# Four graph layers on one core: layer norms, their roots and the third pair's edge preparation moved in the written order

## The chip, the cores and the metric

The kernel runs on one core of a Trainium2 chip. The metric is device microseconds (us) of one execution. Before the change three runs took 2626.66, 2628.72 and 2632.7 us; the median is 2628.72 us. The engines named below are TensorE (PE; PEld is its weight load), VectorE (DVE), ScalarE (ACT), GpSimd (POOL) and SyncE (SP, which issues the DMAs).

## The reference

Input is `x` of 8 batches x 1024 nodes x 64 channels and one 1024 x 1024 adjacency matrix of zeros and ones. Four graph layers follow each other, and each is added to its input and normalised over the 64 channels:

```python
x = _layernorm(x + _L0_gnn_ref(x, adj, ...), axis=-1)   # 8 attention heads and an output head
x = _layernorm(x + _L1_gnn_ref(x, adj, ...), axis=-1)   # Chebyshev: x, A x, 2 A (A x) - x, weights per node
x = _layernorm(x + _L2_gnn_ref(x, adj, ...), axis=-1)   # 3 rounds of message passing
x = _layernorm(x + _L3_gnn_ref(x, adj, ...), axis=-1)   # edge attention: softmax over a masked e, then elu

def _layernorm(x, axis=-1, eps=1e-05):
    m = jnp.mean(x, axis=axis, keepdims=True)
    v = jnp.var(x, axis=axis, keepdims=True)
    return (x - m) / jnp.sqrt(v + eps)
```

The change lies in the part that computes the second to fourth layer.

## The kernel before, in words

`attention_stream` computes the first layer and ends at about 1870 us. `late_layers` computes the other three. The batches go in four pairs, numbered 0 to 3; a tile is 128 nodes (8 per batch). All activations of a pair lie in `x_cur`, as 128 partitions x 1024 values.

Time is cut into numbered slots. Each engine's program is one loop over the slots, written out by hand: in each slot an engine does its pieces in the order in which they are written, and waits on semaphores only for what other engines produce. So the order within an engine is fixed, and how far one engine is ahead of another is not.

A period has 22 slots (`SLOTS`). Pair p does its Chebyshev layer in period p (slots 22p to 22p+21: `turn_x`, `first_order`, `turn_first`, `second_order` in the first six, then sixteen `products`, which VectorE adds up in `accumulate`, eight multiply-adds each), its message passing from `passing_start(p)` on (three rounds of five slots: effects, hidden, news), and its edge attention from `edge_start(p)` on. So in period 2, for instance, TensorE interleaves the Chebyshev products of pair 2, the passing of pair 1 and the edge tiles of pair 0. The three layers of three pairs meet at the turn of a period, called hand-over here: pair p leaves the passing at slot 22p+42, and in the same slots pair p+1 leaves the Chebyshev layer. Hand-over of pair 0 is at slots 42 to 47, of pair 1 at 64 to 69, of pair 2 at 86 to 92. Pair 3 leaves the passing at slot 104.

A layer norm is spread over three slots, as `norm_from` says (slot to kind and pair; kind 1 is behind the Chebyshev layer, kind 2 behind the passing, kind 3 behind the edges):

- in its slot, VectorE centres: `centre`, a sum and a multiply-add over 128x1024 (L1127, L1129);
- in the next, ScalarE squares into `tmp` (`square`, L1311) and VectorE reduces (`variance`, L1136, L1138);
- in the one behind, ScalarE takes the root as Ln and Exp (`root`, L1317, L1319) and VectorE scales (`scale`, L1144).

Behind a kind 1 norm GpSimd copies the pair into `la_v` (`set_v`, L1494 to L1501), from which TensorE's `states` transposes (L975) start the passing. Behind a kind 2 norm TensorE transposes the pair for the edges (`turn_edge_x`, L1014, four and four into two banks), ScalarE copies them out (L1379), TensorE forms the values (`edge_values`, L1025), ScalarE copies these out (L1387, L1388), and TensorE forms the scores of the destinations (`edge_scores`, L1032), which VectorE (L1224) and ScalarE (L1393) copy to `dst`. These four stages are given a slot each by `preparing(slot)`, the first at `edge_start(e) + PREPARE`.

The attention tiles of the edges are numbered T: raised by ScalarE (L1412), masked with a maximum by VectorE (L1230), exponentiated by ScalarE (L1418), transposed by TensorE (`turn_tile`, L1042), copied out by ScalarE (L1401) and VectorE (L1238), used in `mixing` (L1054), copied (L1425), turned back (`back`, L1062) and scaled (`take_back`, L1245, L1248). TensorE writes all results other than products and scores into four banks named `la_thin`, in rotation; a bank is written again only once it has been copied out.

## Time and profile before

| | us |
|---|---|
| median of the three runs | 2628.72 |
| the profiled execution | 2628.13 |
| its span, first to last instruction | 2626.3 |
| PE busy | 2540.7 (97%) |
| DVE busy | 2066.1 (79%) |
| ACT busy | 1683.2 (64%) |
| POOL busy | 1171.0 (45%) |

The 1.8 us between the profiled execution's time and its span lie around the first and the last instruction. "Busy" counts the time in which an instruction is in work; PEclk is the granted clock of TensorE as a share of 2.4 GHz, so 0.50 is 1.2 GHz. A row of the timeline merges neighbouring instructions of one line; the square brackets behind it are the idle time of that engine ahead of it, and what ended it.

### The profile page before, as it was taken

What the parts mean: (1) busy time and instruction counts of PE and PEld (TensorE: products, weight loads), DVE (VectorE), ACT (ScalarE), POOL (GpSimd) and SP (SyncE); (2) the same over time, 40 slices, a digit from 0 to 9 for tenths busy, and PEclk for the clock granted to TensorE, in tenths of its full rate; (3) what the DMA queues carried; (4) which work ended last, traced back from release to release, by engine and by line L of the source; (5) the groups of instructions that cost most, each with busy time, mean ns of one, the idle gap of its engine ahead of it and who ended that gap; (6) DMA issues with size and microseconds to landing.
All of it is one profiled execution on the core that took longest, in us unless ns stands there. A gap on an engine that the chain in (4) does not pass through costs nothing. (4 is left out here: it accounts for less than half of the span.)

```text
span 2626.3 us, 37292 instructions
## 1 busy us (share of the span) xinstructions
PE 2540.7 (97%) x13307; PEld 1288.7 (49%) x13307; DVE 2066.1 (79%) x3215; ACT 1683.2 (64%) x3060; POOL 1171.0 (45%) x382
## 2 busy tenths in 40 slices
PE   7999999999999999999999999999999999998886
PEld 4454454454545545545444544445534445544454
DVE  7988888898888988889889889888473546567257
ACT  5777777777777777777777777777201134344466
POOL 5565565566556656656555655555420100100100
PEclk9999999999999999999999999999999999999898
DMA  4000000000000000000000000000100000000000
GB/s 113 9 13 13 9 9 9 13 5 13 13 9 9 9 13 9 9 13 9 13 13 9 13 13 9 13 9 1 28 1 1 0 1 1 5 5 5 5 5 13
DMA packets 106651, 30.47 MB, mean 12 GB/s; under 512 B 96166, under 2 KB 97254, under 8 KB 106470
## 3 DMA queue, kind: packets, MB, share of 16 engines
q1 hardware_dynamic: 106470, 28.08, 5.2%
q8 instruction: 111, 1.82, 0.4%
q14 instruction: 70, 0.57, 0.1%
HBM read 25.70 MB, written 2.36 MB: 11 GB/s over the span
## 5 line engine op out<-in xcount | busy, mean ns | idle before, releaser
L683 POOL TENSOR_SCALAR st_floor_l<-st_tiles 128x1024 bf16<-128x1024 f32 x288 | 1046.1, 3632 | 743.4 <-DVE st_tiles L441 743.4
L568 ACT ACTIVATE turned<-st_turn 128x512 f32<-128x512 f32 x1152 | 595.4, 603 | 407.6 <-PE st_turn L340 407.6
L441 DVE TENSOR_TENSOR st_tiles<-st_S,graph 128x1024 f32<-128x1024 f32 x576 | 681.2, 1215 | 191.6 <-PE st_S L330 191.6
L561 ACT ACTIVATE st_tiles<-st_tiles,st_neg_max 128x1024 f32<-128x1024 f32 x576 | 661.3, 1161 | 26.5 <-DVE st_neg_max L454 26.5
L340 PEld LDWEIGHTS st_turn<-ident,st_tiles 128*128 128x128 f32 x4608 | 493.2, 141 | 255.8 <-issue 151.7
L340 PE MATMUL st_turn<-ident,st_tiles 128*128 128x128 f32 x4608 | 578.1, 278 | 4.2 <-ACT st_tiles L561 3.8
L330 PE MATMUL st_S<-st_x_t,st_q 64*128 64x512 f32 x2048 | 510.3, 617 | 5.8 <-DVE st_tiles L441 4.3
L363 PE MATMUL st_mix<-turned,x_cur 128*64 128x512 f32 x2048 | 492.9, 602 | 0.0
L454 DVE CUSTOM_DVE_ANT_0 st_tiles<-st_tiles,st_floor_l 128x1024 f32<-128x1024 f32 x288 | 352.0, 1222 | 0.0
L454 DVE CUSTOM_DVE_ANT_0 st_tiles<-st_tiles,st_floor_e 128x1024 f32<-128x1024 f32 x288 | 351.6, 1221 | 0.0
L363 PEld LDWEIGHTS st_mix<-turned,x_cur 128*64 128x64 f32 x2048 | 129.5, 136 | 318.8 <-issue 318.5
L1194 DVE SCALAR_TENSOR_TENSOR x_cur<-la_wide,la_emb,x_cur 128x128 f32<-128x128 f32 x512 | 178.7, 350 | 106.3 <-PE la_wide L966 90.1
L330 PEld LDWEIGHTS st_S<-st_x_t,st_q 64*128 64x128 f32 x2048 | 177.3, 186 | 170.9 <-issue 150.4
L446 DVE TENSOR_SCALAR st_floor_e<-st_tiles 128x1024 bf16<-128x1024 f32 x288 | 199.2, 692 | 7.4
L966 PE MATMUL la_wide<-la_w,la_order 64*128 64x512 f32 x768 | 181.0, 605 | 3.6 <-DVE x_cur L1194 3.0
L984 PE MATMUL la_thin<-turned,la_v 128*128 128x512 f32 x384 | 175.1, 610 | 2.0 <-DVE la_v L1209 2.0
L1510 POOL COPY la_odd<-graph 64x512 f32<-64x512 f32 x16 | 13.5, 843 | 302.1 <-ACT graph L1373 301.6
L1361 ACT ACTIVATE la_even<-la_thin 64x512 f32<-64x512 f32 x24 | 14.2, 592 | 176.1 <-PE la_thin L984 176.1
L984 PEld LDWEIGHTS la_thin<-turned,la_v 128*128 128x128 f32 x384 | 72.8, 195 | 97.6 <-issue 93.8
L561 ACT ACTIVATION_READ_ACCUMULATOR st_tiles<-st_tiles,st_neg_max 128x1 f32 x576 | 119.9, 208 | 0.0
L966 PEld LDWEIGHTS la_wide<-la_w,la_order 64*128 64x128 f32 x768 | 69.3, 186 | 91.2 <-issue 77.6
L1494 POOL COPY la_v<-x_cur 128x1024 f32<-128x1024 f32 x4 | 4.1, 1037 | 224.9 <-DVE x_cur L1144 224.9
(176 smaller groups left out, 2107.3 us busy)
## 6 DMA issues: line engine op xcount, KB each, us to landing
st_scale<-st_scratch SPq DMA_DIRECT2D x128, 128.0 KB, 3.4
graph<-in_adj SPq DMA_DIRECT2D x8, 512.0 KB, 7.8
x_cur<-in_x SPq DMA_DIRECT2D x8, 256.0 KB, 4.9
out<-x_cur SPq DMA_DIRECT2D x7, 256.0 KB, 2.6
la_w<-in_L_gnn_weight SPq DMA_DIRECT2D x6, 256.0 KB, 4.3
st_scratch<-st_row_inv SPq DMA_DIRECT2D x64, 4.0 KB
head_w<-in_L_gnn_Wh SPq DMA_DIRECT2D x2, 256.0 KB, 4.2
st_out_w<-in_L_gnn_W_out SPq DMA_DIRECT2D x1, 256.0 KB, 10.6
```

The lines of the kernel that those rows point to most:

```text
L330: last = pe.matmul(S[:, side, at(0, half, HALF)], own, x_t[rows, batch(u) % 2, at(0, half, HALF)], start=True, stop=True)
L340: last = pe.transpose(bank[:, at(0, j, P)], tiles[:, t % RING, at(0, g * TPH + j, P)], k["ident"][:, :])
L363: last = pe.matmul(mix[half * C:(half + 1) * C, :], value, weights_t[:, u % 2, m, at(0, half, HALF)], start=m == 0, stop=m == NT - 1)
L441: dve.tensor_tensor(tiles[:, t % RING, :], S[:, slot, :], k["graph"][:, i, :], ALU.mult).then_inc(taken[slot], 1)
L446: dve.tensor_scalar(floor_e[:, p % 2, :], tiles[:, early(p) % RING, :], 0.0, NEG_HEADS, ALU.is_equal, ALU.mult).then_inc(floor_e_in, 1)
L454: dve.tensor_tensor_reduce(tiles[:, t % RING, :], tiles[:, t % RING, :], floor[:, p % 2, :], -1.0, BIG, ALU.add, ALU.min, neg_max[:, u % 4 ...
L561: act.activation(tiles[:, t % RING, :], tiles[:, t % RING, :], ACT.Exp, bias=neg_max[:, u % 4, i:i + 1], scale=-1.0, accum_out=row_sum[:, ...
L568: act.activation(weights_t[:, u % 2, g * TPH:(g + 1) * TPH, at(0, i, P)], bank.rearrange("p (t n) -> p t n", t=TPH), ACT.Copy).then_inc(fr ...
L683: pool.tensor_scalar(floor_l[:, p % 2, :], tiles[:, late(p) % RING, :], 0.0, NEG_HEADS, ALU.is_equal, ALU.mult).then_inc(floor_l_in, 1)
L966: last = pe.matmul(bank[:, q, :], orders[order][rows, at(0, t, P)], w[rows, order, at(0, d_half, HALF)], start=order == 0, stop=order == O ...
L984: last = pe.matmul(bank, v[:, m, 0:P], graph_t[:, m, at(0, half, HALF)], start=m == 0, stop=m == NT - 1)
L1194: last = dve.scalar_tensor_tensor(out=acc, in0=banks[:, :, at(0, j, C)], scalar=emb[:, t, d:d + 1], in1=acc, op0=ALU.mult, op1=ALU.add)
```

## The change

Five things move; no instruction is added or removed on any engine, and GpSimd's and SyncE's orders stay as they are.

1. The kind 1 norm (behind the Chebyshev layer) is centred in slot 22(p+1) and no longer in slot 22p+21; its square, variance, root and scale follow a slot later too.
2. On ScalarE, from period 1 on, `root` stands ahead of the copies of tiles (L1401), of `take_edge_x`, `take_effects` and `take_x`; it was behind them. `square` stays behind.
3. On VectorE, the variance of a kind 2 norm stands ahead of the slot's `accumulate`; it was behind it.
4. On VectorE, `centre` (not of kind 3) stands ahead of `take_back`.
5. `preparing` gives the third pair (e = 2) the slots 88 to 91 and no longer 90 to 93.

```diff
     def preparing(slot):
         for e in range(PAIRS):
-            if 0 <= slot - edge_start(e) - PREPARE < 4:
-                return e, slot - edge_start(e) - PREPARE
+            first = edge_start(e) + (0 if e == PAIRS - 2 else PREPARE)
+            if 0 <= slot - first < 4:
+                return e, slot - first
         return None, None
...
-    norm_from.update({SLOTS * p + SLOTS - 1: (1, p) for p in range(PAIRS)})
+    norm_from.update({SLOTS * (p + 1): (1, p) for p in range(PAIRS)})
...
+                if starting(slot - 1, 2) is not None:
+                    variance(2, starting(slot - 1, 2))
                 if c is not None and s >= PRODUCTS:
                     accumulate(c, s - PRODUCTS)
...
-                if slot - 1 in norm_from:
+                if slot - 1 in norm_from and starting(slot - 1, 2) is None:
                     variance(*norm_from[slot - 1])
+                if slot in norm_from and starting(slot, 3) is None:
+                    centre(*norm_from[slot])
                 for e, j in edge_steps(slot):
                     if 3 <= j <= TILES + 1 and j % 2 == 1:
                         take_back(QUARTERS * e + j // 2 - 1)
                 if starting(slot, 3) is not None:
                     finish(starting(slot, 3))
-                if slot in norm_from:
-                    centre(*norm_from[slot])
+                    centre(3, starting(slot, 3))
...
                 for e, j in edge_steps(slot):
                     if 0 <= j + 1 < TILES:
                         exponent(TILES * e + j + 1)
+                if period and slot - 2 in norm_from:
+                    root(*norm_from[slot - 2])
...
-                if period:
-                    norms(slot)
+                if period and slot - 1 in norm_from:
+                    square(*norm_from[slot - 1])
```

In the rows of order that follow, a line number of the kernel after is one higher than of the kernel before on TensorE and VectorE; on ScalarE it is 4 higher for square and root and 2 lower for the copies and tile work.

First place: VectorE, slots 42 to 44, the hand-over of pair 0. `la_total` rows with the row behind them are a centring, `la_var` rows a variance, `la_std` a scale, `la_wide` rows the eight multiply-adds of the last products. Before:

```order
L1127 TENSOR_REDUCE la_total<-x_cur 128x16
L1129 SCALAR_TENSOR_TENSOR x_cur<-la_total,x_cur 128x8x128
L1194 SCALAR_TENSOR_TENSOR x_cur<-la_wide,la_emb,x_cur 128x128 x8
L1136 TENSOR_REDUCE la_var<-la_tmp 128x16
L1138 TENSOR_SCALAR la_var<-la_var 128x16
L1127 TENSOR_REDUCE la_total<-x_cur 128x16
L1129 SCALAR_TENSOR_TENSOR x_cur<-la_total,x_cur 128x8x128
L1144 TENSOR_TENSOR x_cur<-x_cur,la_std 128x8x128
L1136 TENSOR_REDUCE la_var<-la_tmp 128x16
L1138 TENSOR_SCALAR la_var<-la_var 128x16
L1144 TENSOR_TENSOR x_cur<-x_cur,la_std 128x8x128
```

After:

```order
L1128 TENSOR_REDUCE la_total<-x_cur 128x16
L1130 SCALAR_TENSOR_TENSOR x_cur<-la_total,x_cur 128x8x128
L1137 TENSOR_REDUCE la_var<-la_tmp 128x16
L1139 TENSOR_SCALAR la_var<-la_var 128x16
L1195 SCALAR_TENSOR_TENSOR x_cur<-la_wide,la_emb,x_cur 128x128 x8
L1145 TENSOR_TENSOR x_cur<-x_cur,la_std 128x8x128
L1128 TENSOR_REDUCE la_total<-x_cur 128x16
L1130 SCALAR_TENSOR_TENSOR x_cur<-la_total,x_cur 128x8x128
L1137 TENSOR_REDUCE la_var<-la_tmp 128x16
L1139 TENSOR_SCALAR la_var<-la_var 128x16
L1145 TENSOR_TENSOR x_cur<-x_cur,la_std 128x8x128
```

The first variance has gone from behind the multiply-adds to in front of them, and the second centring from in front of the first scale to behind it.

Second place: ScalarE, slots 65 to 68, the hand-over of pair 1. `la_tmp` rows are squares, `la_std` rows roots, `turned<-la_thin` the copies of the last tile, `la_order<-la_thin` the copies of the next pair for its Chebyshev layer, `graph<-la_thin` the copies of mixing (128x256) and of the edge transposes (128x512). Before:

```order
L1311 ACTIVATE la_tmp<-x_cur 128x1024
L1425 ACTIVATE graph<-la_thin 128x256
L1401 ACTIVATE turned<-la_thin 128x4x128 x2
L1345 ACTIVATE la_order<-la_thin 128x512 x2
L1311 ACTIVATE la_tmp<-x_cur 128x1024
L1317 ACTIVATE la_std<-la_var 128x16
L1319 ACTIVATE la_std<-la_std 128x16
L1349 ACTIVATE la_order<-la_thin 128x512
L1317 ACTIVATE la_std<-la_var 128x16
L1319 ACTIVATE la_std<-la_std 128x16
```

After:

```order
L1315 ACTIVATE la_tmp<-x_cur 128x1024
L1423 ACTIVATE graph<-la_thin 128x256
L1321 ACTIVATE la_std<-la_var 128x16
L1323 ACTIVATE la_std<-la_std 128x16
L1399 ACTIVATE turned<-la_thin 128x4x128 x2
L1343 ACTIVATE la_order<-la_thin 128x512 x2
L1347 ACTIVATE la_order<-la_thin 128x512
L1315 ACTIVATE la_tmp<-x_cur 128x1024
L1423 ACTIVATE graph<-la_thin 128x256
L1321 ACTIVATE la_std<-la_var 128x16
L1323 ACTIVATE la_std<-la_std 128x16
```

The first root has gone ahead of the copies of the tile and of the next pair; the second square has gone behind the first copy of the first order, and its root behind the copy of a mixing.

Third place: TensorE, slots 88 to 92, the hand-over of pair 2. `ident,x_cur` is `turn_edge_x`, `la_w,graph` is `edge_values`, `graph,la_dst_w` is `edge_scores`, `ident,la_v` is `states`, `turned,la_v` the effects, `dups,graph` a back product, `turned,graph` a mixing. Before:

```order
L1042 MATMUL la_thin<-ident,turned 128x128 x8
L1062 MATMUL la_thin<-dups,graph 128x64 x2
L1054 MATMUL la_thin<-turned,graph 64x256 x8
L1014 MATMUL la_thin<-ident,x_cur 128x128 x8
L975 MATMUL la_thin<-ident,la_v 128x128 x8
L984 MATMUL la_thin<-turned,la_v 128x512 x8
L1062 MATMUL la_thin<-dups,graph 128x64 x2
L1025 MATMUL la_thin<-la_w,graph 128x130 x8
L1032 MATMUL la_wide<-graph,la_dst_w 128x512 x4
L984 MATMUL la_thin<-turned,la_v 128x512 x8
```

After:

```order
L1043 MATMUL la_thin<-ident,turned 128x128 x8
L1015 MATMUL la_thin<-ident,x_cur 128x128 x8
L1063 MATMUL la_thin<-dups,graph 128x64 x2
L1026 MATMUL la_thin<-la_w,graph 128x130 x8
L1055 MATMUL la_thin<-turned,graph 64x256 x8
L1033 MATMUL la_wide<-graph,la_dst_w 128x512 x4
L976 MATMUL la_thin<-ident,la_v 128x128 x8
L985 MATMUL la_thin<-turned,la_v 128x512 x8
L1063 MATMUL la_thin<-dups,graph 128x64 x2
L985 MATMUL la_thin<-turned,la_v 128x512 x8
```

The transposes, values and scores of the third pair now stand ahead of the states of pair 3; before, only the transposes did.

## Rows read from the trace of the kernel before

**Rows 1.** The page's first part: each engine's busy time, share of the span, instructions.

```profile
PE 2540.7 (97%) x13307; PEld 1288.7 (49%) x13307; DVE 2066.1 (79%) x3215; ACT 1683.2 (64%) x3060; POOL 1171.0 (45%) x382
```

**Rows 2.** Waits, 1880 to 2627 us: who waited <- for whom: total us, times, longest.

```profile
PE la_thin L1014 <- DVE x_cur L1144: 10.4, 3, 5.4
```

**Rows 3.** Timeline at pair 0's hand-over: start, us, engine, line, operation, [idle before <- releaser].

```profile
2077.69 3.05 DVE L1194 SCALAR_TENSOR_TENSOR x_cur<-la_wide,la_emb,x_cur 128x128 f32<-128x128 f32 x8
...
2077.81 1.06 ACT L1311 ACTIVATE la_tmp<-x_cur 128x1024 f32<-128x1024 f32 x1 [9.14 <-DVE x_cur L1129]
...
2080.65 1.21 DVE L1136 TENSOR_REDUCE la_var<-la_tmp 128x16 f32<-128x1024 f32 x1
...
2085.93 1.22 DVE L1144 TENSOR_TENSOR x_cur<-x_cur,la_std 128x1024 f32<-128x1024 f32 x1 [1.48 <-ACT la_std L1319]
...
2087.21 1.09 PE L1014 MATMUL la_thin<-ident,x_cur 128*128 128x128 f32 x8 [3.85 <-DVE x_cur L1144]
...
2088.14 8.73 PE L934 MATMUL la_thin<-turned,x_cur 128*128 128x512 f32 x16
```

**Rows 4.** Windows: start:end, length, busy us (instructions) of PE, PEld, DVE, ACT, POOL, PEclk.

```profile
2083.00:2087.20 4.20, 0.36 (x1) 0.00 (x0) 2.69 (x4) 1.86 (x4) 0.00 (x0) 1.00 0.00 0
2088.10:2091.40 3.30, 3.30 (x6) 1.28 (x5) 1.58 (x3) 1.41 (x4) 1.09 (x2) 0.52 0.02 5
2240.00:2242.00 2.00, 0.93 (x9) 0.70 (x8) 1.86 (x5) 0.00 (x0) 0.00 (x0) 1.00 0.00 0
2431.60:2441.70 10.10, 10.10 (x24) 5.38 (x25) 0.00 (x0) 2.37 (x4) 2.35 (x1) 0.76 0.00 0
2464.30:2474.40 10.10, 10.04 (x17) 4.25 (x18) 3.61 (x7) 2.19 (x4) 0.00 (x0) 0.69 0.01 2
```

**Rows 5.** Timeline at pair 1's hand-over, 2245 to 2250 us.

```profile
2245.11 1.23 DVE L1129 SCALAR_TENSOR_TENSOR x_cur<-la_total,x_cur 128x1024 f32<-128x1024 f32 x1
...
2247.60 1.08 ACT L1401 ACTIVATE turned<-la_thin 128x512 f32<-128x512 f32 x2
...
2249.04 7.09 PE L934 MATMUL la_thin<-turned,x_cur 128*128 128x512 f32 x16
```

**Rows 6.** Timeline at pair 2's hand-over, 2416 to 2446 us.

```profile
2416.85 1.09 PE L1042 MATMUL la_thin<-ident,turned 128*128 128x128 f32 x8
...
2426.37 1.97 PE L1014 MATMUL la_thin<-ident,x_cur 128*128 128x128 f32 x8 [5.44 <-DVE x_cur L1144]
...
2429.47 1.04 POOL L1494 COPY la_v<-x_cur 128x1024 f32<-128x1024 f32 x1 [65.32 <-DVE x_cur L1144]
...
2431.59 1.97 PE L975 MATMUL la_thin<-ident,la_v 128*128 128x128 f32 x8 [3.25 <-POOL la_v L1498]
...
2441.74 0.55 PE L1062 MATMUL la_thin<-dups,graph 128*128 128x64 f32 x4
...
2442.13 2.00 PE L1025 MATMUL la_thin<-la_w,graph 128*128 128x130 f32 x16
...
2445.98 7.13 PE L984 MATMUL la_thin<-turned,la_v 128*128 128x512 f32 x16
```

**Rows 7.** Timeline of pair 3's first rounds, 2455 to 2479 us.

```profile
2455.55 1.02 ACT L1393 ACTIVATE graph<-la_wide 128x1024 f32<-128x1024 f32 x1
...
2456.61 1.27 ACT L1373 ACTIVATE graph<-la_thin,la_b1c 128x512 f32<-128x512 f32 x2
...
2475.79 0.21 ACT L1317 ACTIVATE la_std<-la_var 128x8 f32<-128x8 f32 x1
...
2476.15 1.13 ACT L1412 ACTIVATE turned<-graph,la_src 128x1024 f32<-128x1024 f32 x1
...
2478.46 1.09 PE L1042 MATMUL la_thin<-ident,turned 128*128 128x128 f32 x8 [3.06 <-ACT turned L1418]
```

**Rows 8.** Timeline at pair 3's hand-over, VectorE.

```profile
2525.92 0.16 DVE L1245 RECIPROCAL la_row_inv<-la_row_sum 128x2 f32<-128x2 f32 x1
...
2526.32 1.21 DVE L1127 TENSOR_REDUCE la_total<-x_cur 128x16 f32<-128x1024 f32 x1
```

More of the change, by code:

```diff
@@ L1319, in root @@
                 act.activation(place, place, ACT.Exp, scale=-0.5).then_inc(rooted, 1)
-            def norms(slot):
-                if slot - 1 in norm_from:
-                    square(*norm_from[slot - 1])
-                if slot - 2 in norm_from:
-                    root(*norm_from[slot - 2])
             def last_leaky():
@@ L1438, in _ @@
                 c, (prepared, stage), (m, r, part, half, starts) = cheb_pair(period), preparing(slot), passing_part(slot)
-                if period == 0:
-                    norms(slot)
+                if period == 0 and slot - 1 in norm_from:
+                    square(*norm_from[slot - 1])
+                if period == 0 and slot - 2 in norm_from:
+                    root(*norm_from[slot - 2])
                 if period == 0 and s == 1:
@@ L1447, in _ @@
                         exponent(TILES * e + j + 1)
+                if period and slot - 2 in norm_from:
+                    root(*norm_from[slot - 2])
                 for e, j in edge_steps(slot):
@@ L1468, in _ @@
                     take_first(c, s - 1)
-                if period:
-                    norms(slot)
+                if period and slot - 1 in norm_from:
+                    square(*norm_from[slot - 1])
                 for e, j in edge_steps(slot):
```

## The prediction

> **What bounds the kernel now.** I read the page first: TensorE is busy 97% of the span, the other engines 79% and less [rows 1]. So what counts is where TensorE stands still or runs slowly. The change touches only the part behind 1880 us, so next come TensorE's waits there. Three waits of the edge transposes on VectorE's scale make 10.4 us, the longest 5.4 [rows 2]. All three lie at a hand-over, and I read the timeline of each.
>
> At the hand-over of pair 0 the chain is: last multiply-adds, variance, a second centring of 2.4 us that nobody on TensorE awaits, root, scale at 2085.93, transposes at 2087.21 after 3.85 us idle [rows 3]. The sixteen first-order matmuls behind them then take 8.73 us where the same sixteen take 7.09 at the next hand-over [rows 3, 5]: the granted clock is 0.52 for 3.3 us, which is 1.2 GHz, after the idle stretch; a stop of 1.07 us elsewhere leaves it at 1.00 [rows 4]. At pair 1 TensorE does not wait. At pair 2 there are no Chebyshev matmuls left to cover the norms: 5.44 us idle, transposes at half speed, 3.25 us idle for GpSimd's copy, states and effects at a mean clock of 0.76 [rows 4, 6].
>
> **Part by part.** The order shows that no instruction is added or removed; all terms are waits. I cost each by moving it through the timeline with its own durations.
>
> *Pair 0, −2.7.* The square ends at 2078.87 (2077.81 + 1.06) and its variance may start at once: 1.21 for the reduction, 1.35 with the small instruction behind it (the same ratio in every norm of this size). The multiply-adds follow, 2.96 (2077.69 to 2080.65) [rows 3]. So the scale starts at 2078.9 + 1.35 + 2.96 = 2083.2 and no longer at 2085.93. The root (about 0.45) is ready by 2080.8, since it no longer stands behind the copies and the second square. TensorE starts 1.28 behind the scale, at 2084.5. It is free at 2083.36, so 1.15 us of idleness stay: −2.7. Bounds: −1.5, if the root is late again by the copies' 1.1, and −3.85. What is late next is pair 1's own norm: its scale comes about 1.0 us later, GpSimd's copy with it. The states that need it are thirty microseconds away, and the bias addition queued behind the copy on GpSimd feeds multiply-adds over 20 us away: nothing.
>
> *Clock at pair 0, −1.65.* With 1.15 us idle instead of 3.85 I expect no fall; the nearest row is the stop of 1.07 us at clock 1.00 [rows 4]. The gain is 8.73 − 7.09 = 1.64. Bounds 0 and −1.65.
>
> *Pair 1, +1.0.* Here the root in front of the copies costs. The centring ends at 2246.34 [rows 5]; being ahead of `take_back` makes it 0.40 earlier (the two instructions' step from 2525.92 to 2526.32) [rows 8]. So: square until 2247.0, variance until 2248.45, root until 2248.9; then the two tile copies of 1.08, until 2250.0, where they ended at 2248.68. The first-order matmuls write the bank that the second copy frees. They started at 2249.04, 0.36 behind it [rows 5]; now about 2250.0. Bounds 0 (TensorE takes no harm if the bank is another) and +1.3. VectorE's multiply-adds start 1.6 us later, but the scale still leads the transposes by some 5 us.
>
> *Pair 2, +0.7.* The rows repeat pair 1's, 170.0 us later, up to TensorE's last tile (its transposes end at 2417.94) [rows 5, 6]. The multiply-adds start 1.6 later, at 2418.45, and end at 2421.4; the scale follows, and TensorE's transposes start at 2422.7 and not at 2426.37. That is 4.8 us idle, more than at pair 0, so I take the clock as down: transposes 1.97, second copy by ScalarE until 2425.3. Then the values, 1.84 at full speed: with about 2.1 us of half speed left they end at 2428.3. Here stands the step that speaks against the change. Pair 3's square waits on ScalarE behind the copies of these values, its scale on VectorE behind `take_destinations`, which waits for the scores. From the end of the values: mixing 1.9, scores 1.9, the copy of destinations 1.2, scale to GpSimd 1.3, GpSimd to states 2.1 (2429.47 to 2431.59): 8.4, so the states start at 2436.7, where they started at 2431.59 [rows 6]. States and first effects took 10.15 (to 2441.74), of which the clock of 0.76 over 10.1 us is 2.4: 7.7 at full speed [rows 4, 6]. After 4.6 us idle I charge one more stretch as at pair 0, 1.65, and 0.25 for its edge: 9.6, then the back product's 0.4. The second half of the effects starts at 2446.7, before at 2445.98. The 3.85 us of values and scores (2442.13 to 2445.98) have moved from behind the states into the gap; the states' lateness of 5.1 eats it. Bounds: all at full speed from 2422.7, states at 2434.8, effects at 2442.9, −3.1; half speed to the states, +5.9.
>
> By the Trainium skill, "TensorE: Matmul & The Clock Gate", section "What's actually happening", half speed is the default and only activity lifts it. This case agrees (0.52 behind the 3.85 us of idleness [rows 4]). By it the stretch before the states brings the low clock back, as charged; with a clock that stayed up the sum would be 1.9 us lower.
>
> *Destinations, −1.05.* ScalarE's copy L1393 (2455.55) stands ahead of the hidden layer's copies at 2456.61, for which TensorE's news wait [rows 7]. It moves two slots up, under the first effects. Bounds 0 and −1.06.
>
> *Root in slot 95, −0.35.* Ln and Exp (2475.79 to 2476.15) stand between the effects' copies and the tile work whose exponential TensorE awaits for 3.06 us [rows 7]. Now they are done ahead of the effects. Other roots of kind 3 stand where TensorE doesn't wait: 0.
>
> *Pair 3, −0.3.* Centring 0.40 earlier [rows 8]. The variance then delays a maximum by 1.5 us, which ScalarE takes up while it does its elu; I keep 0.3. Bounds −0.4 and +1.5.
>
> The slot shift of pair 0's Chebyshev norm (slot 22) hides below second-order matmuls: 0.
>
> Sum: −2.7 − 1.65 + 1.0 + 0.7 − 1.05 − 0.35 − 0.3 = −4.35. Against the profiled execution's 2628.13 (span 2626.3, 1.8 around it) that is 2623.8. The median of the runs is 0.6 above it.
>
> **The rivals.** About 0.2% (5.3 us) is what a measurement of this kernel can tell from no change.
>
> *A, the clock turns kinder.* Behind 2464.3 TensorE has 0.69 of its clock over 10.1 us, 3.1 us lost, after three stops of 1.8 to 2.0 us [rows 4]. The first of these shrinks by 1.05. If the fall stays away: 2623.8 − 3.1 = 2620.7; the same if pair 2's gap runs at full speed (2620.0). For it: each stop is barely longer than the harmless one. Against it: two stops stay as they are.
>
> *B, the third pair sooner costs its full bound.* Half speed holds until the states: +5.9 for +0.7, 2629.0, no change to be seen. For it: states and effects ran at 0.76 behind the same kind of gap. Against: the gap is now filled, and filled stretches brought the clock back.
>
> *C, slower.* One mechanism at one place: the clock stays at 1.2 GHz from 2422.7 to the end of the first effects. States at 2441.4, then 7.7 x 2 = 15.4, 0.4: effects at 2457.2, +11.2 for +0.7, total 2634.3. It decides from about 2451 on (where +5 eats the rest). Against it: before, the clock was back 5 us into the effects.
>
> *D, pair 0's gain stays out,* since the transposes wait for a copy or another engine instead: 2628.1 or a little below. Against it: each of its inputs is ready by 2083.
>
> **How the numbers follow.** The sum 0.54, its own range 2621.5 to 2626; A 0.22, B 0.12, C 0.05, D 0.07. The time is the sum's, 2623.8. The range: A's lower time less 1.5 for the scatter of the runs, 2618.5; above, B's, 2629. Faster by over 0.2% (below 2623.4 against the median) takes A and a third of the sum's case: 0.40. Slower by over 0.2% is C and a little: 0.06. Within: 0.54.
>
> **What would show it.** Right: transposes of pair 0 with about 1.1 us of idleness, and PEclk 1.00 behind them; first order of pair 1 about 1.0 later relative to its tile's transposes; states of pair 3 about 14 us behind the transposes of edge pair 2 (they were 5.2); no L1393 ahead of the hidden copies. Wrong: states under 12 us behind those transposes, or a low clock at pair 0. The forecast fails if a wait appears on TensorE in the products, which now has none of weight.

## The result, and the profile of the changed kernel

Ten runs of the changed kernel have a median of 2621.23 us (2620.03 to 2626.17), ten of the kernel before 2628.14. The ratio is 0.9978 with an interval of 0.9968 to 0.9988: 5.8 us faster, 3.1 to 8.4. The profiled execution took 2620.03 us, its span is 2618.2. Without the change two of the ten runs took 2623.6 us, 3.1 less than the next; neither of its two profiled executions (2628.13 and 2632.56) is of that kind, so what follows holds for the kind that was profiled.

The page of the changed kernel (line 1, busy time) and, from TensorE's waits, the two that answer to [rows 2]; the columns are total, times, longest:

```profile
PE 2536.0 (97%) x13307; PEld 1287.0 (49%) x13307; DVE 2066.2 (79%) x3215; ACT 1683.2 (64%) x3060; POOL 1170.5 (45%) x382
...
PE la_thin L1015 <- DVE x_cur L1145: 7.0, 3, 4.7
...
PE la_thin L976 <- POOL la_v L1500: 4.6, 1, 4.6
```

The wait for the scale has lost 3.4 us and the states have a wait of 4.6 (3.25 in [rows 6]). The timeline of the hand-over of pair 0 in the changed kernel, against [rows 3] (columns: start, time, engine, line, operands, number; in brackets the idle time ahead and what ended it):

```profile
2075.88 1.06 ACT L1315 ACTIVATE la_tmp<-x_cur 128x1024 f32<-128x1024 f32 x1 [9.14 <-DVE x_cur L1130]
2076.97 1.22 DVE L1137 TENSOR_REDUCE la_var<-la_tmp 128x16 f32<-128x1024 f32 x1 [1.12 <-ACT la_tmp L1315]
...
2078.31 3.05 DVE L1195 SCALAR_TENSOR_TENSOR x_cur<-la_wide,la_emb,x_cur 128x128 f32<-128x128 f32 x8
...
2081.28 1.22 DVE L1145 TENSOR_TENSOR x_cur<-x_cur,la_std 128x1024 f32<-128x1024 f32 x1
...
2082.55 1.09 PE L1015 MATMUL la_thin<-ident,x_cur 128*128 128x128 f32 x8 [1.11 <-DVE x_cur L1145]
2083.47 7.03 PE L935 MATMUL la_thin<-turned,x_cur 128*128 128x512 f32 x16
```

The variance follows the square at once, the scale follows the multiply-adds, TensorE waits 1.11 us for 3.85, and the sixteen first-order matmuls run at full speed. The same view at pair 1, against [rows 5]:

```profile
2242.40 0.21 ACT L1323 ACTIVATE la_std<-la_std 128x16 f32<-128x16 f32 x1
2242.52 1.06 ACT L1399 ACTIVATE turned<-la_thin 128x512 f32<-128x512 f32 x2
2243.25 0.63 PE L1063 MATMUL la_thin<-dups,graph 128*128 128x64 f32 x4 [0.80 <-ACT turned L1399]
2243.71 7.08 PE L935 MATMUL la_thin<-turned,x_cur 128*128 128x512 f32 x16
```

The tile copies stand behind the root, and a back product waits 0.80 us for the first of them. At pair 2, against [rows 6]:

```profile
2417.30 1.97 PE L1015 MATMUL la_thin<-ident,x_cur 128*128 128x128 f32 x8 [4.70 <-DVE x_cur L1145]
...
2420.01 2.71 PE L1026 MATMUL la_thin<-la_w,graph 128*128 128x130 f32 x16
...
2423.09 1.06 ACT L1315 ACTIVATE la_tmp<-x_cur 128x1024 f32<-128x1024 f32 x1
2424.18 1.22 DVE L1137 TENSOR_REDUCE la_var<-la_tmp 128x16 f32<-128x1024 f32 x1 [3.76 <-ACT la_tmp L1315]
...
2426.55 1.23 DVE L1225 COPY graph<-la_wide 128x1024 f32<-128x1024 f32 x1 [0.94 <-PE la_wide L1033]
2427.69 1.22 DVE L1145 TENSOR_TENSOR x_cur<-x_cur,la_std 128x1024 f32<-128x1024 f32 x1
...
2431.07 1.45 PE L976 MATMUL la_thin<-ident,la_v 128*128 128x128 f32 x8 [4.56 <-POOL la_v L1500]
...
2432.31 8.41 PE L985 MATMUL la_thin<-turned,la_v 128*128 128x512 f32 x16
```

The square of pair 3 (2423.09) stands behind the copies of the edge values, and its scale (2427.69) behind the copy of the destinations. So the states start 13.8 us behind the transposes; it was 5.2. The values (L1026) now run in between, 2.71 us where 1.95 is full speed.

**Where the time went.** Executions of one kernel scatter by 7 us (the changed one) to 11 us (the one before), so totals say little about a term of one. I cut each profiled execution at five instructions of TensorE: the turns of pair 1's x tiles (1944.86 in the changed kernel), the first product of pair 0's edge values (2090.34), the mixing behind pair 2's first order at the hand-over of pair 1 (2250.73), the news of pair 3 (2451.26), and the end of the span. A length is the difference of two starts. All kernels below are in the table, by the names of their sections.

| execution | pair 0 | pair 1 | pair 2 | last | sum |
|---|---|---|---|---|---|
| before | 149.92 | 159.36 | 201.28 | 168.96 | 679.52 |
| before, second | 151.02 | 159.35 | 201.35 | 169.10 | 680.82 |
| changed | 145.48 | 160.39 | 200.53 | 166.94 | 673.34 |
| changed, second | 145.49 | 160.39 | 201.21 | 166.89 | 673.98 |
| forecast difference | −4.35 | +1.0 | −0.35 | −0.65 | −4.35 |
| norm of kind 1 back | 150.95 | 160.39 | 196.93 | 166.51 | 674.78 |
| variance behind | 144.90 | 166.05 | 202.61 | 167.25 | 680.81 |
| centring behind | 145.49 | 160.79 | 200.73 | 166.72 | 673.73 |
| third pair later | 145.48 | 160.39 | 201.73 | 166.77 | 674.37 |
| roots of kind 3 behind | 145.49 | 160.39 | 200.20 | 167.54 | 673.62 |
| orders of pairs 0 and 1 | 144.90 | 159.35 | 201.56 | 166.95 | 672.76 |
| norm back at pair 2 alone | 145.50 | 160.38 | 197.52 | 167.28 | 670.68 |
| norm hurried | 145.48 | 160.39 | 194.44 | 166.61 | 666.92 |
| hurried, third pair later | 145.50 | 160.40 | 201.42 | 166.55 | 673.87 |
| both edits | 144.90 | 159.34 | 195.41 | 166.62 | 666.27 |

Where the order is the same, pairs 0 and 1 repeat within 0.02 us in the changed kernel; pair 2 and the last stretch move by up to 0.7 with the clock, and pair 0 of the kernel before by 1.1.

### The profile page after: what moved, and what is told of

The parts are those of the page before. It is cut to its first block and busy times, and to the rows that moved or that the text cites. A ratio compares the mean times of both kernels' runs of the same rounds, so it can differ in the third digit from the quotient of the medians.

```text
span 2618.2 us, 37292 instructions
## 1 busy us (share of the span) xinstructions
PE 2536.0 (97%) x13307; PEld 1287.0 (49%) x13307; DVE 2066.2 (79%) x3215; ACT 1683.2 (64%) x3060; POOL 1170.5 (45%) x382
## 3 DMA queue, kind: packets, MB, share of 16 engines
q8 instruction: 111, 1.82, 0.4%
```

## The experiments

**The same kernels again.** The changed kernel and the kernel before, nothing altered.

> The changed kernel itself, not altered, to see what one profiled execution of it is worth. My theory (the terms at the pairs are the gain, the 1.9 us that the profiled run of the changed kernel has already won ahead of the late layers, in instructions that the change does not touch, are chance): 2621 to 2624 us, the edge transposes of pair 0 again about 9.1 us behind the turns of pair 1's x tiles (11.81 in the kernel before), TensorE idle ahead of them for about 1.1 us (3.85 before), the first order behind them 7.0 us (8.73 before); the start of the late layers anywhere from 1856 to 1861 us. The rival (the change in some way speeds the part ahead of the late layers as well): that start stands at 1856.6 us again, within 0.3.

(The turns meant there stand in slot 44 and are those of pair 2.) Measured: median 2622.22, ratio 0.9977 (0.9967 to 0.9986); profiled 2625.58, and yet every distance at pairs 0 and 1 as in the first execution. The late layers start at 1861.61 us, not 1856.59: just past the range I gave, and not the rival's. The whole 5 us have arisen by 30 us into the run, in matmuls that no part of the change touches.

> The kernel before, not altered, for a second trace of it. My theory (what differs ahead of the late layers is how the first four groups of score matmuls run, 1.99 us for eight at full clock and 3.78 at half): the late layers start 4.9 us later than in the changed kernel's profiled execution where two of these groups run slow, 2.6 where one does, 0 where none does; behind it the distances at pair 0 are 11.8 us and 3.85 again, and from the first product of the late layers to the end the kernel takes 5.5 to 6.5 us more than the changed kernel. The rival (the kernel before is slow ahead of the late layers by itself): a start 2.6 us later with all groups at 1.99.

Measured: median 2631.91, ratio 1.0008 (0.9998 to 1.0017); profiled 2632.56; late layers from 1861.55, with two slow groups. Pair 0 repeats its 11.8 us and its wait (3.86). From the first product of the late layers to the end it takes 7.6 us more than the changed kernel's first execution and 7.1 more than its second, above the 5.5 to 6.5 expected. The timelines of the early score matmuls, eight each: first of the changed kernel, then of its second execution, then of the kernel before:

```profile
14.79 1.99 PE L330 MATMUL st_S<-st_x_t,st_q 64*128 64x512 f32 x8 [1.26 <-ACT st_q L575]
19.43 1.99 PE L330 MATMUL st_S<-st_x_t,st_q 64*128 64x512 f32 x8 [2.66 <-DVE st_tiles L441]
```

```profile
16.86 3.78 PE L330 MATMUL st_S<-st_x_t,st_q 64*128 64x512 f32 x8 [1.26 <-ACT st_q L575]
23.31 3.17 PE L330 MATMUL st_S<-st_x_t,st_q 64*128 64x512 f32 x8 [2.66 <-DVE st_tiles L441]
```

```profile
15.44 1.99 PE L330 MATMUL st_S<-st_x_t,st_q 64*128 64x512 f32 x8 [1.26 <-ACT st_q L575]
20.08 3.50 PE L330 MATMUL st_S<-st_x_t,st_q 64*128 64x512 f32 x8 [2.66 <-DVE st_tiles L441]
```

None slow, two slow, one slow; the late layers start at 1856.6, 1861.6 and 1859.2. In all fourteen profiled executions that start is at 1856.6 to 1857.2 with no slow group, 1858.4 to 1859.2 with one and 1861.1 to 1862.2 with two. Of the 8.1 us between the two first profiled spans 2.6 arise there, and 0.7 of them are given back by 1945 us: 1.9 us are no merit of the change. Behind 1945 us it wins 6.18 (first pair of executions) or 6.84 (second), 5.5 to 7.5 over all four pairings.

**Norm of kind 1 back** (the first change undone).

```diff
-    norm_from.update({SLOTS * (p + 1): (1, p) for p in range(PAIRS)})
+    norm_from.update({SLOTS * p + SLOTS - 1: (1, p) for p in range(PAIRS)})
```

> The changed kernel with the first change undone: the norms of kind 1 start one slot sooner, as in the kernel before, the other four stay. My theory (the hand-over of pair 0 is won because VectorE no longer has the norm of kind 1 in front of the scale on which the edge transposes wait): the second centring, 2.4 us by the row of the changed kernel, stands ahead of that scale again, TensorE is idle about 3.5 us ahead of the edge transposes of pair 0 (1.11 in the changed kernel), and the first order behind them takes 8.7 us instead of 7.03, since the clock has fallen; pair 1 as in the changed kernel, pair 2 about 1 us less: 3 to 4 us above the changed kernel in all. The rival (the variance put ahead of the multiply-adds is what wins pair 0): idle stays below 1.8 us and the whole within 1 us of the changed kernel.

Measured: median 2623.66, ratio 0.9982 (0.9974 to 0.9991); 1.4 us above the changed kernel run beside it, and 0.8 to 1.4 in the table. VectorE and TensorE at pair 0:

```profile
2088.41 1.22 DVE L1130 SCALAR_TENSOR_TENSOR x_cur<-la_total,x_cur 128x1024 f32<-128x1024 f32 x1
2089.55 1.22 DVE L1145 TENSOR_TENSOR x_cur<-x_cur,la_std 128x1024 f32<-128x1024 f32 x1
...
2090.83 1.97 PE L1015 MATMUL la_thin<-ident,x_cur 128*128 128x128 f32 x8 [3.63 <-DVE x_cur L1145]
2092.59 9.14 PE L935 MATMUL la_thin<-turned,x_cur 128*128 128x512 f32 x16
```

The second centring (ends where the scale begins) is back in front, and pair 0 costs 5.47 us more: 2.52 of waiting, 2.95 of clock. So the first change carries the gain of pair 0, the rival falls. The 3 to 4 us expected in all did not come. What I missed lies at pair 2, where undoing it wins 3.6 to 4.3 us and not 1: the transposes wait 7.21 us, but the states then wait for nothing. The first change has a price there, and the sum hid it.

**Variance behind** (the third change undone).

```diff
-                if starting(slot - 1, 2) is not None:
-                    variance(2, starting(slot - 1, 2))
...
-                if slot - 1 in norm_from and starting(slot - 1, 2) is None:
+                if slot - 1 in norm_from:
                     variance(*norm_from[slot - 1])
```

> The changed kernel with the third change undone: the variance of kind 2 stands behind the multiply-adds again. My theory: at pair 0 the scale comes sooner, so that TensorE is idle about 0.4 us ahead of the edge transposes (1.11 in the changed kernel), 0.7 us won; at pair 1 the root, which now stands ahead of the copies on ScalarE, waits for the later variance, and the copies behind it give the first order up to 2.7 us later than in the changed kernel; pair 2 within 0.3. In all about 2 us above the changed kernel. The rival (the third change is what pair 0's gain rests on): TensorE's idle time ahead of the edge transposes of pair 0 grows to 2 us or more, and the loss stands there, not at pair 1.

Measured: median 2631.88, ratio 1.0009 (1.0000 to 1.0018). Pair 0 wins 0.58 as said (idle 0.53). Pair 1 loses 5.66, twice what I gave:

```profile
2244.24 3.04 DVE L1195 SCALAR_TENSOR_TENSOR x_cur<-la_wide,la_emb,x_cur 128x128 f32<-128x128 f32 x8
...
2247.20 1.21 DVE L1137 TENSOR_REDUCE la_var<-la_tmp 128x16 f32<-128x1024 f32 x1
...
2248.65 0.21 ACT L1319 ACTIVATE la_std<-la_var 128x16 f32<-128x16 f32 x1 [3.85 <-DVE la_var L1139]
...
2249.74 1.09 PE L1063 MATMUL la_thin<-dups,graph 128*128 128x64 f32 x4 [3.54 <-ACT turned L1397]
...
2250.62 9.59 PE L935 MATMUL la_thin<-turned,x_cur 128*128 128x512 f32 x16
```

The root in front of the copies waits for a variance behind the multiply-adds, the copies wait with it, TensorE stands still for 3.54 us, and then the first order takes 9.59 for 7.08: half the loss is the wait (2.7), half the clock. Pair 2, where I expected 0.3 at most, loses 1.4 to 2.1 more. A root in front of the copies needs its variance in front of the multiply-adds: without the third change all that the five win is gone (680.81 in the sum, against the 2 us that I gave).

**Centring behind** (the fourth undone).

```diff
-                if slot in norm_from and starting(slot, 3) is None:
-                    centre(*norm_from[slot])
                 for e, j in edge_steps(slot):
                     if 3 <= j <= TILES + 1 and j % 2 == 1:
                         take_back(QUARTERS * e + j // 2 - 1)
...
-                    centre(3, starting(slot, 3))
+                if slot in norm_from:
+                    centre(*norm_from[slot])
```

> The changed kernel with the fourth change undone: the centring stands behind the copies of the back products again on VectorE. My theory: the waits ahead of the edge transposes stay within 0.4 us of the changed kernel at every pair, pair 1's copies lose or win 0.4, and the 0.3 us at pair 3 come back: in all 0.3 to 1 us above the changed kernel. The rival (the centring in front is what lets the edge transposes of pair 0 start early): idle time ahead of them grows from 1.11 us to 2 or more, the clock falls, and the whole is 3 us or more above.

Measured: median 2624.44, ratio 0.9984 (0.9974 to 0.9993). In the table 0.40 at pair 1, where the back product waits 1.20 us for 0.80, 0.0 at pair 0, 0.2 at most at pair 2, and the last stretch no longer. The rival falls. The last stretch hides a cost, though. TensorE at the hand-over of pair 3 (news and edge transposes), in the changed kernel and in this one:

```profile
2514.53 1.95 PE L1007 MATMUL la_thin<-la_new_w,graph 128*128 128x128 f32 x16
...
2530.41 2.31 PE L1015 MATMUL la_thin<-ident,x_cur 128*128 128x128 f32 x8 [1.16 <-DVE x_cur L1145]
```

```profile
2520.35 1.95 PE L1007 MATMUL la_thin<-la_new_w,graph 128*128 128x128 f32 x16
...
2536.62 2.31 PE L1015 MATMUL la_thin<-ident,x_cur 128*128 128x128 f32 x8 [1.16 <-DVE x_cur L1145]
```

From the one to the other it is 15.88 us in the changed kernel and 16.27 here. In all fourteen profiled executions that distance is 15.87 or 15.88 where the centring stands in front, and 16.27 or 16.28 where it stands behind (here and in both of the kernel before). So the centring is worth 0.40 at pair 3, as it is at pair 1; the total doesn't show it, since from these transposes to the end this execution took 0.5 us less than the changed kernel.

**Third pair later** (the fifth undone).

```diff
-            first = edge_start(e) + (0 if e == PAIRS - 2 else PREPARE)
+            first = edge_start(e) + PREPARE
```

> The changed kernel with the fifth change undone: the third pair is prepared at slots 90 to 93 again. My theory: the states of pair 3 come about 5 us sooner behind the edge transposes of pair 2, but the values and scores then run behind them, 3.85 us of TensorE, and the copies of the destinations stand ahead of the hidden ones again, 1.06 us: at the end within 1 us of the changed kernel, 0.2 us less by the sum of these. Rival one (the third pair sooner costs its full bound and the rest of the change carries it): 2 to 5 us less than the changed kernel. Rival two (the third pair sooner is itself the gain): 2 us or more above it. At pairs 0 and 1 every distance is as in the changed kernel.

Measured: median 2624.84, ratio 0.9986 (0.9977 to 0.9995). Pair 2 takes 201.73 us, 0.5 to 1.2 more than in the changed kernel; by these distances both rivals fall, and my 0.2 less as well. (The median is 2.6 above that of the changed kernel run beside it, the lowest run 0.9. As the runs fall into groups, the median of eleven depends much on which group the sixth is in.) The states start 5.0 us sooner, and values, scores and destinations behind them take it all back.

**Roots of kind 3 behind.**

```diff
-                if period and slot - 2 in norm_from:
+                if period and slot - 2 in norm_from and starting(slot - 2, 3) is None:
                     root(*norm_from[slot - 2])
...
                 if period and slot - 1 in norm_from:
                     square(*norm_from[slot - 1])
+                if period and starting(slot - 2, 3) is not None:
+                    root(3, starting(slot - 2, 3))
```

> The changed kernel with the second change undone for the norms of kind 3 alone: their roots stand behind the copies and the square again on ScalarE; the roots of kinds 1 and 2 stay in front. It is about the last stretch, from the news of the hidden layer at pair 2 to the end of the program, which took 168.96 and 169.10 us in two executions of the kernel before and 166.94 and 166.89 in two of the changed one, 1.4 us more of a gain than was forecast. My theory (the roots of kind 3 carry most of these 2.1 us): the stretch takes 168 us or more, the wait of the tile transposes behind the first effects is 3.06 us again (2.72 in the changed kernel), and pairs 0 and 1 are untouched. The rival (apart from the 0.35 us of that root it is the clock, which falls more kindly behind the smaller stop ahead of the news): the stretch takes 166.9 to 167.5 us.

Measured: median 2626.1, ratio 0.9986 (0.9977 to 0.9996), last stretch 167.54, at the upper end of the rival's: 0.6 more than in the changed kernel, and not the 168 or more of my theory. TensorE in the changed kernel, then in this one:

```profile
2471.01 1.09 PE L1043 MATMUL la_thin<-ident,turned 128*128 128x128 f32 x8 [2.72 <-ACT turned L1416]
2471.94 7.03 PE L985 MATMUL la_thin<-turned,la_v 128*128 128x512 f32 x16
```

```profile
2472.53 1.09 PE L1043 MATMUL la_thin<-ident,turned 128*128 128x128 f32 x8 [3.05 <-ACT turned L1416]
2473.46 8.73 PE L985 MATMUL la_thin<-turned,la_v 128*128 128x512 f32 x16
```

The wait grows by 0.33, the term of the root in slot 95. The effects behind it lose 1.70 to the clock, and 1.4 to 1.5 come back between 2531 and 2577 us. The 1.70 can't be put down to the root: in the run with the norm of kind 1 back the same effects took 8.73 us too, behind a wait of 2.71. Most of the 2.1 us is thus not in these roots.

**Orders of pairs 0 and 1.**

```diff
-                if starting(slot - 1, 2) is not None:
+                if starting(slot - 1, 2):
                     variance(2, starting(slot - 1, 2))
...
-                if period and slot - 2 in norm_from:
+                if period and slot - 2 in norm_from and starting(slot - 2, 2) not in (0, 1):
                     root(*norm_from[slot - 2])
```

(and the variance of pair 0 and the two roots in the places where they stood before; these lines are left out here).

> The changed kernel with the second and third change undone where the sum had them cost something: at pair 0 VectorE takes the variance of the norm of kind 2 behind the multiply-adds again and ScalarE its root behind the copies, at pair 1 ScalarE takes that root behind the copies. My theory: TensorE's idle time ahead of the edge transposes of pair 0 is 0.5 us (1.11 in the changed kernel), 0.6 won, the first order behind them 7.0 us as before; at pair 1 the wait of the first back product for its copy, 0.80 in the changed kernel, goes, and with it 0.96. In all 1.5 us less than the changed kernel once the first 30 us of the run agree. The rival (the root belongs in front, because whoever waits for it is late otherwise): the edge transposes of pair 1 or its states come later by more than the root's place wins, and the whole is 1 us or more above the changed kernel.

Measured: ratio 0.9972 (0.9961 to 0.9984), median 2621.25. Pair 0 wins 0.58 and pair 1 1.04, as said; pair 2, whose order is untouched, gives back 0.35 to 1.03. The rival falls: with root and copies in their old order nothing at pair 1 is late. So the second and the third change win nothing at pairs 0 and 1: pair 0 is 0.58 faster without them, and pair 1 is back at the 159.35 of the kernel before once its root stands behind the copies. The gain of pair 0 is the first change's. What the second and third are worth together at pair 2 was not run.

**Norm back at pair 2 alone.**

```diff
-    norm_from.update({SLOTS * (p + 1): (1, p) for p in range(PAIRS)})
+    norm_from.update({SLOTS * (p + 1) - (p == PAIRS - 1): (1, p) for p in range(PAIRS)})
```

> The changed kernel with the first change undone at pair 2 alone: there the norm of kind 1 starts one slot sooner. My theory, from the run with the whole first change undone (at pair 2 it was 3.6 us faster than the changed kernel, 5.5 us slower at pair 0, and no different at pair 1): pairs 0 and 1 as in the changed kernel, TensorE idle about 7.2 us ahead of the edge transposes of pair 2 (4.70 there), no wait ahead of the states, and the end of the effects 3.6 us sooner; in all 3.5 us less than the changed kernel once the first 30 us agree. The rival (those 3.6 us were the clock's, which happened to fall kindly in that execution): the states come at the same distance as there but the effects behind them run at 1.2 GHz again, and 1 us or less is left.

Measured: ratio 0.9964 (0.9949 to 0.9978), median 2618.47; 3.0 to 3.7 us won at pair 2, 2.7 to 3.3 in the sum. The transposes wait 7.21 us, the states follow the scores without a wait and the first effects run at full speed. The 3.5 expected were a little much. The first change is a gain at pair 0 and a loss at pair 2.

**Norm hurried at pair 2.**

```diff
+                if slot == SLOTS * PAIRS + 1:
+                    scale(1, PAIRS - 1)          # VectorE, slot 89, ahead of take_destinations
...
+                if slot == SLOTS * PAIRS + 1:
+                    square(1, PAIRS - 1)         # ScalarE, slot 89, ahead of take_edge_values
                 if prepared is not None and stage == 1:
                     take_edge_values(prepared)
+                if slot == SLOTS * PAIRS + 1:
+                    root(1, PAIRS - 1)
```

> The changed kernel, and at pair 2 the norm of kind 1 hurried: in slot 89 ScalarE takes its square and its root ahead of and right behind the copies of the edge values, and VectorE its scale ahead of the destinations. My theory (the 4.56 us for which TensorE waits ahead of the states of pair 3 are the chain square, root, scale, GpSimd's write, each standing behind other work of its engine): the states start 4 us sooner, TensorE is idle 0.6 us ahead of them and no longer at 1.2 GHz behind them, so that the effects end 4 to 5.6 us sooner than in the changed kernel. The rival (what is put in front delays the copies of the edge values and the destinations, and the scores and the hidden products take their place): values or scores wait for 1 us or more that they did not wait for before, and less than 2 us is left at the end of the effects.

Measured: ratio 0.9953 (0.9937 to 0.9968), median 2615.76. The same view as above, pair 2:

```profile
2420.09 1.06 ACT L1317 ACTIVATE la_tmp<-x_cur 128x1024 f32<-128x1024 f32 x1 [0.18 <-DVE x_cur L1130]
...
2423.19 0.22 ACT L1323 ACTIVATE la_std<-la_var 128x16 f32<-128x16 f32 x1
...
2423.68 1.23 DVE L1145 TENSOR_TENSOR x_cur<-x_cur,la_std 128x1024 f32<-128x1024 f32 x1 [1.07 <-ACT la_std L1325]
2424.62 1.99 PE L1033 MATMUL la_wide<-graph,la_dst_w 64*128 64x512 f32 x8
...
2427.09 1.09 PE L976 MATMUL la_thin<-ident,la_v 128*128 128x128 f32 x8 [0.48 <-POOL la_v L1506]
...
2428.02 7.03 PE L985 MATMUL la_thin<-turned,la_v 128*128 128x512 f32 x16
```

Counted from the mixing at pair 1, the square is 3.4 us earlier, the scale 4.4; the states wait 0.48 us for 4.56, and the effects take 7.03 for 8.41. Pair 2 wins 6.1 to 6.8, over my 4 to 5.6; against the first execution 4.1 of it is the states' wait, 1.7 the clock in states and effects, and 0.3 the work ahead, which ran at a kinder clock. No new wait appears.

**Hurried, third pair later**: the last edit and that of "third pair later" together.

> The hurried norm of kind 1 at pair 2, with the fifth change undone as well (the third pair prepared at slots 90 to 93). My theory (what the third pair sooner does is to put the values and scores under the 4.56 us that the states wait, so it pays only while that wait is there or is replaced by them): the states come 4 us sooner than with the third pair sooner, but the values and scores run behind them, so the end stands 1 to 2 us above the run with the hurried norm alone. The rival (the third pair sooner matters only through the order on ScalarE and VectorE, which the hurried norm already gives): within 0.5 us of it or less.

Measured: ratio 0.9976 (0.9967 to 0.9984), median 2622.06. TensorE at pair 2:

```profile
2417.49 1.09 PE L1015 MATMUL la_thin<-ident,x_cur 128*128 128x128 f32 x8 [0.42 <-DVE x_cur L1145]
2426.31 1.97 PE L976 MATMUL la_thin<-ident,la_v 128*128 128x128 f32 x8 [7.73 <-POOL la_v L1506]
2428.08 8.84 PE L985 MATMUL la_thin<-turned,la_v 128*128 128x512 f32 x16
```

Both theories miss: pair 2 takes 7.0 us more, not 1 to 2. Counted from the mixing at pair 1, the states come only 0.6 us sooner than with the third pair sooner, after 7.73 us of waiting in which values and scores (3.85 us) could have run. And they come at the same distance (175.4 us) as in the run "third pair later", whose norm isn't hurried: with the third pair later nothing stood in front of the norm, so there was nothing to hurry. Pair 2 in the four kernels: neither edit 201.73, the hurried norm alone 201.42, the third pair sooner alone 200.53 or 201.21, both 194.44. Each alone is worth 0.3 to 1.2 us, both together 7.3.

**Both edits**: "orders of pairs 0 and 1" and "norm hurried" together.

> Both edits together that each helped alone: the orders of pairs 0 and 1 of the second run of four (variance of kind 2 behind the multiply-adds at pair 0, its root behind the copies at pairs 0 and 1) and the hurried norm of kind 1 at pair 2. My theory (the two act at hand-overs that lie 160 us and more apart, so their gains add): 1.55 us less than the hurried norm alone, 2611 to 2613 us where the first matmuls run at full clock, TensorE idle 0.5 us ahead of the edge transposes of pair 0, no wait of the back product at pair 1, states of pair 3 0.5 us late. The rival (what is won early is lost behind pair 2, where the part of the stream at 1.2 GHz grows): no less than the hurried norm alone, within 0.5 us.

Measured: ratio 0.9954 (0.9941 to 0.9966), median 2615.18, profiled 2613.08: 12 to 13 us under the kernel before, and no measurable gain over the hurried norm alone. Pairs 0 and 1 win their 1.63 again, pair 2 gives 0.97 back. Why pair 2 loses up to 1 us whenever pairs 0 and 1 get faster, I can't tell from two executions.

## Why the prediction was right, and where it missed

The forecast was 2623.8, the median is 2621.2, inside the range. The gain, 0.22%, lies just past the 0.2% that I had called the bound, with an interval that reaches to both sides of it; so "faster" (0.40) came in, by little, and not "within" (0.54), which I had held likelier. From 1945 us on the profiled executions differ by 5.5 to 7.5 us and not by 4.35. In the first pair of executions the terms of the hand-overs lie within 0.4 us of the sum; most of the surplus is a term that it put at nothing.

- *Pair 0, −2.7:* −2.74 (transposes at 2082.55 and 2087.21, less the 1.92 by which the stretch ahead differed).
- *Clock at pair 0, −1.65:* −1.70 in the first pair of executions, −2.8 in the second, where the kernel before ran its transposes at half speed as well. The bound of −1.65 was read from one execution and was no bound.
- *Pair 1, +1.0:* +1.03, though not in the row I named: it is the back product that waits for the tile copy, ahead of the first order.
- *Pair 2, +0.7:* +0.30 at the second half of the effects, +0.90 in the second executions. States 13.8 us behind the transposes, forecast about 14.
- *Destinations, −1.05:* −1.06; the wait ahead of the news is 0.76 us, it was 1.82.
- *Root in slot 95, −0.35:* −0.34, and 0.33 back when undone.
- *Pair 3, −0.3:* −0.40, the centring, shown by the run with the centring behind. The further 0.1 that I took off for the variance did not come.
- *The clock behind the news, 0 in the sum:* this is the step that failed. Root and pair 3 stood for the whole last stretch with −0.65, and it measured −2.0 to −2.2. The effects behind the news account for about 1.0 of it. They are here in the timeline of the kernel before and of the changed one:

```profile
2464.36 10.17 PE L984 MATMUL la_thin<-turned,la_v 128*128 128x512 f32 x16 [2.00 <-DVE la_v L1209]
```

```profile
2458.27 9.14 PE L985 MATMUL la_thin<-turned,la_v 128*128 128x512 f32 x16 [1.44 <-DVE la_v L1210]
```

In the second executions of the two kernels these effects took 8.52 and 9.08 us, and it is the next sixteen that differ, 8.46 against 7.03; with both, 0.9 to 1.1 us are the clock's. That is a third of the 3.1 us that rival A gave, at its place: of the three stops ahead of these effects (1.82, 1.88 and 2.00 us) the first has shrunk to 0.76, and the third to 1.44, because the transposes ahead of it ran slower (1.65 us for 1.09). With the root (0.34) and the centring (0.40) that makes 1.8 of the 2.0. That the shorter stop is the cause was not shown by a run.

The clock in the last stretch stays partly open. Some forty us of it (2543 to 2584 us in the kernel before) run in one of two ways: the kernel before (first row) and the run with the hurried norm (second), by windows (columns: stretch, length, busy times of PE, PEld, DVE, ACT, POOL, granted clock, DMA share, GB/s):

```profile
2564.40:2583.70 19.30, 14.57 (x89) 9.64 (x88) 16.03 (x30) 12.34 (x21) 0.00 (x0) 0.78 0.06 14
```

```profile
2551.70:2569.60 17.90, 12.72 (x90) 8.59 (x88) 16.16 (x32) 12.90 (x22) 0.00 (x0) 0.90 0.06 13
```

By the lengths behind the news it goes with the effects. Five executions took 28.8 to 29.7 us from the news to the next mixing and 137.7 to 137.9 from there to the end, seven took 27.3 to 27.8 and then 139.2 to 139.5; the two of the kernel before alone took 29.0 and then 140. What decides between the ways was not found: the clock's term is measured, its cause is not known.

Rival B (the third pair sooner costs 5.9) and C fell: the clock was back within the values, and the mixing and the scores behind them took 1.95 and 1.99 us, full speed. It fell again in the 4.56 us ahead of the states, as the sum had charged. D fell with the 1.11 us of idleness.

## What to carry to other kernels

Before moving a step forward, look at what stands behind it in each engine's order: the third pair sooner filled a gap of TensorE, but put its copies in front of the norm that ends the next gap, and only with that norm in front of them was it worth 7 us, and not 0.5 to 1.2. One edit can need another (a root in front needs its variance in front: 7 us lost without it), and a set can hold edits that win nothing, so undo them one at a time, and pairs of them too, and compare distances between fixed instructions, not totals. Where totals scatter in steps, find the step first; here it was decided before the first 30 us were over.

## What was not expected of the hardware

The first score matmuls of a run take 1.99 us for eight or up to 3.79, and this makes groups of executions some 2.5 and 5 us apart, in all fourteen that were profiled. (It is not the only source of scatter: the two runs of 2623.6 us of the kernel before are faster than its profiled ones would be with no slow group, 2625.6 at best. No trace shows why.) The granted clock has to be read with care here. Windows of the second execution of the changed kernel, where eight matmuls took 3.78 us from 16.86 on, and of the kernel before, whose slow group began at 20.08:

```profile
18.00:20.00 2.00, 2.00 (x8) 0.58 (x4) 0.00 (x0) 0.00 (x0) 0.00 (x0) 1.00 0.34 79
```

```profile
20.00:22.00 2.00, 1.92 (x6) 0.98 (x8) 1.79 (x3) 0.14 (x1) 2.00 (x1) 0.50 1.14 245
```

The first says 1.00 beside matmuls of twice their length, the second 0.50. The 1.00 isn't a measured clock: the trace of that execution has its first record of the clock at 20.6 us, a rise, and a stretch ahead of the first record is printed as 1.00. In the kernel before the first record is at 12.9 us, and the fall to 0.50 at 19.8 us is the second. The Trainium skill, "TensorE: Matmul & The Clock Gate", section "What's actually happening", says that the number of slow matmuls at the start differs from run to run of one kernel; these executions agree, with none, one or two groups of the first three.
